# Row maxima written into the attention operands by 4-byte transfers instead of a transpose and a copy

## What was changed

VectorE's `neg` tile gets four buffers, one for each chunk. The transpose on TensorE (4 a group, each of which also took a turn of the three score banks) and the copy on ScalarE are gone. For each chunk SyncE issues eight transfers, one for each column of `neg`: 128 values of 4 bytes, one from each partition, into 512 contiguous bytes of the row of `q_op`. That is 32 transfers a group where there were 8. VectorE's join waits, before it writes a `neg` buffer again, until the transfers of the group before have landed.

```diff
--- before.py
+++ after.py
@@ -810,8 +810,7 @@
         v_op = [sb(f"v_op{i}", [P, NK, GH * VW]) for i in range(NB_OP)]
         probs = [sb(f"probs{i}", [P, GH, HQ]) for i in range(4)]
         part = [sb(f"part{i}", [P, 2, 2, 4]) for i in range(2)]
-        neg = [sb(f"neg{i}", [P, 8], F32R) for i in range(2)]
-        m_row = [sb(f"m_row{i}", [8, P], F32R) for i in range(4)]
+        neg = [sb(f"neg{i}", [P, 8], F32R) for i in range(4)]
         o_sb = [sb(f"o_sb{i}", [P, HQ]) for i in range(2)]
         rec = sb("rec", [P, 4, GH])
         att = sb("att", [P, 2 * NK, D])
@@ -845,13 +844,11 @@
         MAX_UNITS = UNITS // 2
         CHUNK = 8
         CHUNKS = MAX_UNITS // CHUNK
-        TURN_AT = {2 * CHUNK * c + 21: c for c in range(CHUNKS - 1)}
-        OWN_TURN = 5
         OUT_COPY, OUT_TURN = 3, 13
         OUT_ENTRY = (OUT_TURN + 1) // 2
         SIDE = HQ // 2
         R1 = MAX_UNITS + 2
-        R2 = UNITS + CHUNKS
+        R2 = UNITS
         K_LOAD = 14
 
         def ring1(g, first):
@@ -861,15 +858,10 @@
             return ((MAX_UNITS if first else MAX_UNITS - 1) + r) % 2
 
         def ring2(g):
-            return g * R2 + (CHUNKS - 1)
+            return g * R2
 
         def bank2(u, r):
-            return (CHUNKS - 1 + (R2 % 3) * u + r) % 3
-
-        def turn_entry(c):
-            at = sorted([OWN_TURN, *TURN_AT])
-            n = OWN_TURN if c == CHUNKS - 1 else [a for a in TURN_AT if TURN_AT[a] == c][0]
-            return n + 1 + at.index(n)
+            return ((R2 % 3) * u + r) % 3
 
         assert R1 % 2 == 0
 
@@ -915,19 +907,19 @@
                 sp.dma_start(v_op[u][:], scratch["v"][ds(b * S, S), ds(hg * (GH * VW), GH * VW)]
                              .rearrange("(k p) c -> p k c", p=P)).then_inc(v_in[u], 16)
 
-            def send_max(g, u, chunks, entry):
+            def send_max(g, u, chunks):
                 for c in chunks:
                     half, pair = divmod(c, PAIRS)
-                    sp.wait_ge(s["s2_read"], entry(c) + 4)
-                    for x in range(2):
-                        r = 64 * x + S2_ROWS - 1
-                        sp.dma_start(q_op[u][r:r + 1, pair, half * HQ:(half + 1) * HQ]
-                                     .rearrange("o (q c) -> o q c", q=4).bitcast(F32),
-                                     m_row[c][4 * x:4 * x + 4].bitcast(F32)).then_inc(m_in[c], 16)
+                    sp.wait_ge(s["neg_ok"], g * CHUNKS + c + 1)
+                    for i in range(8):
+                        r = 64 * (i // 4) + S2_ROWS - 1
+                        q0 = half * HQ + i % 4 * P
+                        sp.dma_start(q_op[u][r:r + 1, pair, q0:q0 + P].bitcast(F32),
+                                     neg[c][:, i:i + 1].bitcast(F32)).then_inc(m_in[c], 16)
 
             load(0, 0)
             load(1, 1)
-            send_max(0, 0, range(CHUNKS - 1), lambda c: c)
+            send_max(0, 0, range(CHUNKS - 1))
 
             def group(g, u, turn, has_prev, has_next):
                 if has_next and not (isinstance(g, int) and g + 2 >= GROUPS):
@@ -936,10 +928,9 @@
                         sp.wait_ge(s["pv_done"], g * (2 * NK) + NK)
 
                     load((g + 2) % GROUPS, (u + 2) % 3)
-                entry = lambda c: ring2(g) + turn_entry(c)
-                send_max(g, u, [CHUNKS - 1], entry)
+                send_max(g, u, [CHUNKS - 1])
                 if has_next:
-                    send_max(g + 1, following(u, turn)[0], range(CHUNKS - 1), entry)
+                    send_max(g + 1, following(u, turn)[0], range(CHUNKS - 1))
 
             groups(sp, group)
             for i in range(NB_OP):
@@ -1051,11 +1042,13 @@
                 v.tensor_reduce(part[c_ % 2][:, kh, :, qb], p1[bank][:], AX.X, ALU.max,
                                 negate=True).then_inc(s["s1_read"], 1)
 
-            def join(c_, done):
+            def join(c_, done, sent):
 
                 dve.wait_ge(s["s1_read"], done)
+                if sent:
+                    dve.wait_ge(m_in[c_], sent)
                 pt = part[c_ % 2]
-                v.tensor_tensor(neg[c_ % 2][:], pt[:, 0].rearrange("p x q -> p (x q)"),
+                v.tensor_tensor(neg[c_][:], pt[:, 0].rearrange("p x q -> p (x q)"),
                                 pt[:, 1].rearrange("p x q -> p (x q)"), ALU.min).then_inc(s["neg_ok"], 1)
 
             def output(g, half, use, bank):
@@ -1093,7 +1086,7 @@
             for w in range(MAX_UNITS):
                 max_unit(w, w % 2, w)
                 if w % CHUNK == CHUNK - 1:
-                    join(w // CHUNK, w + 3)
+                    join(w // CHUNK, w + 3, 0)
             weights()
 
             def group(g, u, turn, has_prev, has_next):
@@ -1107,7 +1100,7 @@
                             join(*due)
                             due = None
                         if w % CHUNK == CHUNK - 1:
-                            due = (w // CHUNK, base + (r + 2))
+                            due = (w // CHUNK, base + (r + 2), (g + 1) * 128)
                         w += 1
                     if n % HALF == OUT_TURN and (n >= HALF or has_prev):
                         pg, ph = (g, 0) if n >= HALF else (g - 1, 1)
@@ -1135,19 +1128,9 @@
             act.sem_inc(s["o_ok"], 1)
             act.sem_inc(s["pv_done"], NK)
 
-            def row_copy(g, use, bank, c):
-
-                act.wait_ge(s["s2_ps"], use + 1)
-                if not (isinstance(g, int) and g == 0):
-                    act.wait_ge(m_in[c], g * 32)
-                a.copy(m_row[c][:], p2[bank][0:8, 0:P]).then_inc(s["s2_read"], 1)
-
             def output_copy(g, half):
                 act.wait_ge(s["pv_done"], (g * 2 + half) * NK + 2 * NK)
                 a.copy(o_sb[half][:], p_o[:]).then_inc(s["o_ok"], 1)
-
-            for c in range(CHUNKS - 1):
-                row_copy(0, c, c % 3, c)
 
             def group(g, u, turn, has_prev, has_next):
                 base, r = ring2(g), 0
@@ -1159,12 +1142,6 @@
                         act.wait_ge(s["pv_done"], g * (2 * NK) + (half * NK + kb - 3 + NK))
                     a.activation(probs[kb % 4][:, h], p2[bank2(u, r)][:], ACT.Exp).then_inc(s["s2_read"], 1)
                     r += 1
-                    if n == OWN_TURN:
-                        row_copy(g, base + r, bank2(u, r), CHUNKS - 1)
-                        r += 1
-                    elif n in TURN_AT and has_next:
-                        row_copy(g + 1, base + r, bank2(u, r), TURN_AT[n])
-                        r += 1
                     if n % HALF == OUT_COPY and (n >= HALF or has_prev):
                         output_copy(*((g, 0) if n >= HALF else (g - 1, 1)))
                 if not has_next:
@@ -1185,11 +1162,6 @@
                 lo = 64 * x
                 return t.matmul(p1[bank][:, x], q_op[u][lo:lo + S1_ROWS, pair, q0:q0 + P],
                                 k_op[u][lo:lo + S1_ROWS, pair, kh * 512:(kh + 1) * 512], start=True, stop=True)
-
-            def turn_max(done, use, bank, c):
-                pe.wait_ge(s["neg_ok"], done)
-                pe.wait_ge(s["s2_read"], use + 1)
-                t.transpose(p2[bank][0:8, 0:P], neg[c % 2][:].bitcast(F32), ident[:]).then_inc(s["s2_ps"], 1)
 
             def score(u, bank, n):
 
@@ -1226,9 +1198,6 @@
                 pe.wait_ge(s["s1_read"], w + 1)
                 max_half(0, w % 2, w, 1)
                 max_half(0, w % 2, w, 0).then_inc(s["s1_ps"], 1)
-                if w % CHUNK == 2 and w >= CHUNK:
-                    c = w // CHUNK - 1
-                    turn_max(c + 1, c, c % 3, c)
 
             def group(g, u, turn, has_prev, has_next):
                 b1, r1 = ring1(g, not has_prev), 0
@@ -1240,7 +1209,7 @@
                     if has_next and n == 0:
                         pe.wait_ge(k_in[nu], (nt + 1) * (16 * K_LOAD))
                     if l == 0 or l == PAIRS:
-                        pe.wait_ge(m_in[half * PAIRS + l // PAIRS], g * 32 + 32)
+                        pe.wait_ge(m_in[half * PAIRS + l // PAIRS], g * 128 + 128)
                     if n == 0:
                         pe.wait_ge(v_in[u], (turn + 1) * 16)
                     pe.wait_ge(s["s2_read"], b2 + (r2 + 1))
@@ -1254,12 +1223,6 @@
                         if n % 2:
                             ins.then_inc(s["s1_ps"], 1)
                             r1 += 1
-                        if n in TURN_AT:
-                            turn_max((g + 1) * CHUNKS + (TURN_AT[n] + 1), b2 + r2, bank2(u, r2), TURN_AT[n])
-                            r2 += 1
-                    if n == OWN_TURN:
-                        turn_max(g * CHUNKS + CHUNKS, b2 + r2, bank2(u, r2), CHUNKS - 1)
-                        r2 += 1
                     if l % 2 and (n > GH or has_prev):
 
                         side = l % GH // 2
```

## The computation

```python
kqv = x @ W_kqv.T
k, q, v = split(kqv)                         # (B, H, S, hd) = (8, 16, 1024, 16)
score = einsum('bhsd,bhnd->bhsn', q, k) / 16 + alibi_bias[None]
attn = softmax(score, axis=-1)               # float32
out = einsum('bhsn,bhnd->bhsd', attn, v)
# result: x + out + moe(layernorm(x)) + shared_mlp(layernorm(x))
```

## Baseline

| what | value |
|---|---|
| time, median of 3 (lowest to highest) | 2771.41 us (2770.78 to 2777.27) |
| profiled execution: its time, its span | 2775.58 us, 2774.0 us |
| mean granted TensorE clock | 0.963 of full speed, 1.00 in the attention from 1400 us on |
| busy in the window 1900 to 2600 us | PE 685.19, DVE 655.9, ACT 582.84, POOL 244.27 us of 700 |
| mean busy share of the 16 DMA engines, same window | 0.41 |
| L1192 TensorE transpose of `neg` | x128, median 274 ns |
| L1143 ScalarE copy to `m_row` | x128, median 238 ns |
| L1058 VectorE join | x128, median 157 ns |
| L924 transfers `m_row` to `q_op` | x256, 2 KB each, about 573 ns of issue each |
| one group's load (15 transfers for group g + 2): first issue, issue of the last (V) | 2038.70 us, 2044.82 us |
| the transpose of chunk 3 (unit 5) of the same group | starts at 2039.24 us |
| the same point of two successive half groups (VectorE pieces in the chain of waits) | 2041.05 and 2062.43 us |

### Profiler output for the unedited kernel

The page is one execution under the profiler, slowest core; times in us unless marked ns, Lnnn a source line. Parts: engine busy times, 40 slices in busy tenths (PEclk is TensorE's granted clock), DMA queues, the critical chain, the costliest instruction groups (busy, mean ns, idle before and its releaser), DMA issues.

```text
span 2774.0 us, 60818 instructions
## 1 busy us (share of the span) xinstructions
PE 2532.2 (91%) x20308; PEld 1612.1 (58%) x20309; DVE 1920.3 (69%) x2893; ACT 1546.1 (56%) x3402; POOL 885.3 (32%) x1154
## 2 busy tenths in 40 slices
PE   6876877889989999998499999999999999999998
PEld 5766777789979999988133333333333333333333
DVE  6654333334435555554699999999999999999994
ACT  3332222223323333333078888888888888888887
POOL 3222333337822222222110151442514425143250
PEclk9997999989989999999599999999999999999999
DMA  8992322224212222222542452533525435254330
GB/s 282 374 363 40 44 40 40 46 55 137 84 50 68 69 69 69 70 66 60 84 78 50 68 95 48 94 75 63 100 44 95 77 60 101 42 97 79 59 72 22
DMA packets 180247, 244.80 MB, mean 88 GB/s; under 512 B 45148, under 2 KB 124188, under 8 KB 180072
## 3 DMA queue, kind: packets, MB, share of 16 engines
q1 hardware_dynamic: 150104, 166.47, 27.9%
q0 software_dynamic: 29984, 76.12, 9.5%
HBM read 148.31 MB, written 93.79 MB: 87 GB/s over the span
## 4 chain that ended last, share of the span: by engine, by line
PE 41%; DVE 9%; issue 1%; ACT 0%; SPq 0%; DMA 0%; POOLq 0%; POOL 0%; DVEq 0%
PE p_o L1209 18%; PE p L1199 15%; DVE part L1051 9%; PE p L1186 7%; PE p L1192 1%; ACT probs L1160 0%; DMA k_op<-ali_scratch 0%; PE p L1219 0%; POOLq L964 0%; POOL q_op L963 0%; SPq L910 0%; SPq L897 0%; ACT o_sb L1147 0%; DVE neg L1058 0%; DVE fin L1033 0%
## 5 line engine op out<-in xcount | busy, mean ns | idle before, releaser
L1051 DVE TENSOR_REDUCE part<-p 128x2 f32<-128x1024 f32 x1024 | 1243.6, 1224 | 107.6 <-PE p L1186 98.2
L1160 ACT ACTIVATE probs<-p 128x512 f32<-128x512 f32 x2048 | 1111.4, 597 | 244.5 <-PE p L1199 211.0
L1186 PE MATMUL p<-k_op,q_op 50*128 50x512 f32 x2048 | 759.9, 462 | 42.7 <-DMA k_op<-ali_scratch 32.4
L1199 PE MATMUL p<-q_op,k_op 51*128 51x512 f32 x2048 | 760.6, 451 | 33.0 <-DVE part L1051 27.9
L1209 PE MATMUL p_o<-probs,v_op 128*32 128x256 f32 x8192 | 655.4, 391 | 5.4 <-ACT o_sb L1147 1.4
L1199 PEld LDWEIGHTS p<-q_op,k_op 51*128 51x128 f32 x2048 | 317.5, 185 | 459.9 <-ACT probs L1160 355.5
L711 ACT CAST ht_hi<-pe_h 128x256 fp32r<-128x256 f32 x264 | 98.4, 373 | 595.8 <-PE pe_h L647 522.9
L1209 PEld LDWEIGHTS p_o<-probs,v_op 128*32 128x32 f32 x8192 | 163.0, 108 | 336.3 <-ACT probs L1160 248.0
L1186 PEld LDWEIGHTS p<-k_op,q_op 50*128 50x128 f32 x2048 | 307.8, 188 | 57.7 <-issue 32.6
L749 DVE TENSOR_TENSOR ht_lo<-pe_h,ht_hi 128x256 fp32r<-128x256 f32 x264 | 112.0, 424 | 227.5 <-ACT ht_hi L712 204.6
L616 POOL DMA_INDIRECT xe<-xn_scratch,ids x136 | 128.7, 946 | 403.4 <-DMA ids<-lists_scratch 396.3
(11 more groups left out here) (189 smaller groups left out, 4391.5 us busy)
## 6 DMA issues: line engine op xcount, KB each, us to landing
qk_scratch<-qk_out SPq DMA_DIRECT2D x32, 1024.0 KB, 12.3
k_op<-qk_scratch SPq DMA_DIRECT2D x192, 128.0 KB
q_op<-qk_scratch SPq DMA_DIRECT2D x192, 128.0 KB
yr_scratch<-y SPq DMA_DIRECT2D x136, 128.0 KB
v_scratch<-v_out SPq DMA_DIRECT2D x16, 1024.0 KB, 16.8
v_op<-v_scratch SPq DMA_DIRECT2D x32, 512.0 KB, 9.6
x<-in_x POOLq DMA_DIRECT2D x16, 512.0 KB, 9.9
xn_scratch<-xn POOLq DMA_DIRECT2D x16, 512.0 KB, 8.7
```

The costliest lines, as they stand in the source:

```text
L1051: v.tensor_reduce(part[c_ % 2][:, kh, :, qb], p1[bank][:], AX.X, ALU.max, negate=True).then_inc(s["s1_read"], 1)
L1160: a.activation(probs[kb % 4][:, h], p2[bank2(u, r)][:], ACT.Exp).then_inc(s["s2_read"], 1)
L1186: return t.matmul(p1[bank][:, x], q_op[u][lo:lo + S1_ROWS, pair, q0:q0 + P], k_op[u][lo:lo + S1_ROWS, pair, kh * 512:(kh + 1) * 512], star ...
L1199: t.matmul(p2[bank][:], k_op[u][lo:lo + S2_ROWS, pair, kb * P:(kb + 1) * P], q_op[u][lo:lo + S2_ROWS, pair, half * HQ:(half + 1) * HQ], st ...
```

## Expected

It took TensorE to bound the attention, with VectorE nearly as full: of 52 us freed, 1.65 us a group, it expected 1.1 us over 32 groups, 35 us, giving 2737 us, between 2720 and 2768 us.

## On the chip

The kernel now needs 0.6% more time.

The changed kernel is slower: 2794.15 us (median of 23 runs) against 2776.05 us (23 runs, 2764.46 to 2786.54). The ratio is 1.006, interval 1.004 to 1.008. One run, of 2821.21 us, was in a slower state and stands apart; the others lie between 2766.84 and 2806.27 us, a spread of 39 us where the kernel before had 22 us. The profiled execution has a span of 2785.2 us against 2774.0 us.

What follows compares the result with a forecast made beforehand.

Steps and rivals of the forecast that it cites:

- a gain of 35 us: Attention: 1.1 us a group of the 1.65 us of TensorE time freed, over 32 groups, 35 us in all.
- this way to the slow side: Small transfers: single values pass the DMA engines more slowly, chunk 3 about 2 us late per group, about 2800 us; slower 0.14.
- that margin of 4 us: Chunk 3's row behind the load: lands at 2054.4 us, unit 34 needs it near 2058.6 us, some 4 us left.
- The 52 us that TensorE should get back: Attention on TensorE: four transposes in each of 32 groups, 0.41 us each, give back 52 us if nothing else steps in.
- the 0.55 forecast: Attention: gain per half group in us; the prediction itself gave 1.1 us a group.
- VectorE as the next limit: Attention: VectorE's 1224 ns reductions, one per 1.24 us pair, leave 2.0 us of slack a group, which limits the gain.
- Throughput of the small transfers: SyncE: 32 transfers a group at some 0.57 us of issue fill 18 of 42.8 us, beside 6 us for the load.
- ScalarE's copies off the path: Attention on ScalarE: its 128 copies of 238 ns are off the path.

## Looking back

### Why the prediction was wrong

It forecast 2737 us, a gain of 35 us or more than one per cent; the kernel became 0.6% slower.

**The main cause of the outcome: the fourth chunk's row of maxima arrives late.** The prediction said that its transfers would land with the load's last one, 9.6 us after that one's issue, and that "some 4 us are left, which should do". In the changed kernel the row landed 11.7 to 15.5 us after that issue, in the median 14.4. In the group looked at it was 15.4 us, 5.8 us later than assumed, and 1.31 us too late. V itself landed there 11.8 us after its issue, 2.2 us later than assumed, and the 1024 single values of the eight transfers were all there only 3.6 us after V. The eight took 6.8 us to issue where two had taken 1.2, but the last of them had been issued 4.5 us before V landed, so the issue was not what the row waited for at the end. In about 1150 us TensorE waited 18 times for the row, 16.3 us in all, and twice such a wait was followed by 24 and 10 us at half clock (1.2 GHz). Those falls stretched three half groups to 27.21, 26.18 and 26.61 us, where late ones without them took about 22.4 and others 21.1, about 4.8 + 5.1 + 4.2 = 14 us. With nothing changed but the order of issue, the late chunk ahead of the load, the waits and the falls vanished, and the kernel went from 1.006 to 0.9939 of the time before; in the attention that was 26.0 us, of which the clock makes about 14, which leaves 12 for the standstills. Over the whole attention these add up to 18.4 us in 20 waits, so a part of them was given back; how was not measured. With the order kept, but two transfers of fixed rows in place of the eight of single values, the row was in time as well (ratio 0.9919): it takes the single values and the place behind the load together. And with the kernel before changed only so that its row came late, TensorE waited 32 times, 32.1 us in all, the clock fell behind two of the waits, and the kernel took 1.5% longer.

The prediction did name this way to the slow side, with 2 us a group and 2800 us; it gave it 0.14, which was far too little. That 2800 us lies near the measured 2794 is partly luck: it is 64 us of lateness beside a gain of 35, and measured were about 18 us of standstills and 14 us of low clock, which it did not name, beside a gain of 11 to 18.

The failed step is that margin of 4 us between the landing of the fourth chunk's row and its use. It took the median landing of the V transfer of the kernel before, and the landing of lone 0.5 KB transfers (2.0 us), and put nothing for the two meeting in the same queue. Even in the kernel before, a row of maxima behind the load landed 8.3 to 11.7 us after V's issue. The Trainium skill (DMA: Bandwidth & Descriptors, Queues, rings and completion order) says that each DMA engine takes the descriptors of one ring in order. The trace agrees: the eight were issued while V was in flight, and the last of them landed 3.6 us after it. The margin was also smaller while GpSimd's gathers and stores moved data: of the 21 groups with this traffic the row was late in 19 (median landing 14.8 us after V's issue), of the 8 groups without it in one, by 0.77 us (median 12.7 us). No run took that traffic away.

**The 52 us that TensorE should get back.** Each transpose was priced at 0.41 us of the order of work, four to a group. The pair of units with a transpose did last 1.57 us where a plain one lasts 1.24. But one of the two transposes in each half group, that of unit 5 or 37, stood right where the products of the next half need the output tile copied away by ScalarE. With the transpose gone TensorE waits for that copy instead: 15.8 us in 50 waits, where there had been 0.2 us, and that pair again takes 1.57 us. So only one transpose of two was worth anything, and the undisturbed half group fell by 0.29 us (21.39 to 21.10), not by the 0.55 forecast. Over some 62 half groups that is 18 us, half of the 35; with the late row cured, the attention was in fact 11.4 us shorter than before when the late chunk was sent first, and 15.2 us shorter with the fixed rows; what took the rest was not measured. Cutting the copy to 256 of its 512 columns removed the wait (13.0 us to 1.5 us) and brought the half group to 20.90 us, which shows that the copy held it.

**VectorE as the next limit.** The prediction took part of the gain away because VectorE had only 2.0 us of slack a group. That was the wrong engine: the half group still fell when the copy was cut. VectorE's waits for TensorE grew from 54.9 to 67.8 us.

**Throughput of the small transfers.** The prediction counted only SyncE's time to issue them and nothing for a load on the DMA engines. In the mean that was right: with all 1024 of them, but the late chunk sent first, the kernel was faster than before, and the undisturbed half group with them (21.11 us) is that with rows of a fixed tile. The average was right and the deadline was not.

**ScalarE's copies off the path.** That held: before the change only one weight load waited for one, 0.8 us.

**The clock.** The prediction had no term for it. In the two kernels with late rows together the clock fell behind 4 of 52 waits of 0.2 to 1.6 us. These four waits were 1.10, 1.11, 1.48 and 1.63 us long, while others of 1.31 to 1.61 us passed without a fall, so the length alone does not decide it. In the profiles of the four kernels without late rows it did not fall once it had risen at the attention's entry. Each of these is one profile, so how often it happens is known only roughly. The Trainium skill (TensorE: Matmul & The Clock Gate, HAM oscillation — how this bites in real kernels) describes a clock that falls during waits for a DMA, with the work behind it running slow. The trace agrees on that, but the waits of that section's example are longer than any of these: here 1.1 us was enough.

### What to carry to other kernels

Before a transfer is made smaller or more numerous, find the one with the least slack, and price its landing behind whatever the same queue carries then, in the busiest group and not in the mean. If the margin is a few microseconds, issue the urgent transfers first: here that cost nothing, as the load had time to spare. Work that is removed from a full engine is worth its length only if nothing else was waiting out the same gap: look at the waits that end just behind it. And a standstill of 1.1 to 1.6 us on TensorE cost another 4 to 10 us when the clock fell behind it, so small stalls deserve more weight than their sum.

### What the runs showed of the hardware

A transfer of 512 bytes as 128 single values counts as 144 packets: q1 had 150104 packets before and 295512 after, a difference of 145408 = 1024 x (128 + 16) - 256 x 8. The subtracted term is 256 transfers of four rows, with four packets of data and four more each. The Trainium skill (DMA: Bandwidth & Descriptors, Why a DMA increments its semaphore by 16 and not by 1) says that each engine taking part ends with a write to the semaphore, and that the number of engines follows from the sizes of the outer dimensions; with 16 engines for 128 values and 4 for four rows the sum comes out exactly.

Such packets are cheap by throughput. The share of q1 rose from 27.9% of 2774.0 us to 31.1% of 2785.2 us, on 16 engines: (866 - 774) x 16 / 145408 = 10 ns a packet. Eight of these transfers behind a load nevertheless landed 5.5 to 10.2 us (median 7.6) after the issue of the last had begun; ahead of the load it was 2.0 us in the median. Most took 0.60 us of SyncE's time to issue, and single ones up to 3.1 us.

At the entry of the attention the clock is low in every kernel. It rises to 1.00 some 16 to 21 us after the first score matmul: at 1397.0 us before, 1393.9 us in the changed kernel, 1407.9 us with chunk 3 first, 1385.8 us with the fixed rows, 1407.4 us with the late row in the kernel before, 1419.3 us with the half copy. That is why a fixed window such as 1400 to 1420 us shows 1.00 in some kernels and 0.52 to 0.81 in others. The attention only begins later there: its first matmul starts between 1330.4 and 1361.6 us, and from it to the first score matmul all six kernels take 36.7 or 36.8 us. These 31 us come from the stages ahead of it, which none of the edits touches, and they are part of the spread of the times; the distances of first to last turned output do not contain them.
